# Fused gate, self-attention, cross-attention and MLP layer: the self keys expanded by ScalarE from PSUM, and the self attention's division moved ahead of the first rotation

## The diff under test

POOL's `expand_self` and the tile `kT` are gone. ACT's step `expand_kT` stands where `copy_kT` stood and writes `kself` from the PSUM bank by four copies, each 128x256, scaled by one column of `head_self`. The score products and `weigh_self` wait for `kself_done` in place of `kexp_done` and `kT_copied`. On DVE `divide_self` moves ahead of `rotate1`.

```diff
-        kT = sb("kT", D)
...
-            def expand_self(j, p):
-                after(pool, s_sc[1], j)
-                pool.wait_ge(kT_copied, j + 1)
-                gp.tensor_tensor(kself[:, :].rearrange("p (g h k) -> p g h k", g=4, h=HQ),
-                                 kT[:, :].rearrange("p (g k) -> p g k", g=4).unsqueeze(2).to_broadcast([P, 4, HQ, SEQ]),
-                                 cst[:, CONST["head_self"]].unsqueeze(1).unsqueeze(3).to_broadcast([P, 4, HQ, SEQ]),
-                                 ALU.mult).then_inc(kexp_done, 1)
...
             def body(do):
-                do(expand_self, 2)
                 do(slot_of, 3)
...
-            def copy_kT(j, p):
-                after(act, kexp_done, j)
-                copy(kT[:, :], B[5][:, D:2 * D], qkT_ready, j + 1, kT_copied)
+            def expand_kT(j, p):
+                after(act, s_sc[1], j)
+                act.wait_ge(qkT_ready, j + 1)
+                k_of = B[5][:, D:2 * D].rearrange("p (g k) -> p g k", g=4)
+                head_of = cst[:, CONST["head_self"]]
+                for n in range(HQ):
+                    last = sc.activation(kself[:, :].rearrange("p (g h k) -> p g h k", g=4, h=HQ)[:, :, n, :], k_of, ACT.Copy,
+                                         scale=head_of[:, n:n + 1])
+                last.then_inc(kself_done, 1)
...
                 do(copy_qT, 1)
-                do(copy_kT, 1)
+                do(expand_kT, 1)
...
                 do(split_qkv(0), 0)
+                do(divide_self, 2)
                 do(rotate1, 1)
-                do(divide_self, 2)
                 do(rotate, 1)
...
-                    pe.wait_ge(kexp_done, j + 1)
+                    pe.wait_ge(kself_done, j + 1)
...
-                    pe.wait_ge(kT_copied, j + 1)
+                    pe.wait_ge(kself_done, j + 1)
```

More of the change, by code:

```diff
@@ L213, in build @@
         lpart_done = [sem(f"lpart_done{c}") for c in "qkv"]
-        (qkT_ready, kT_copied, qT_copied, ckv_ready, ckT_copied, cv_copied, pv_ready, rden_done, att_done, attT_ready,
+        (qkT_ready, kself_done, qT_copied, ckv_ready, ckT_copied, cv_copied, pv_ready, rden_done, att_done, attT_ready,
          atthi_done, attlo_done, dense_ready, latt_done, h1_done, ss2_done, v2_done, rstd2_done) = map(sem, (
-             "qkT_ready", "kT_copied", "qT_copied", "ckv_ready", "ckT_copied", "cv_copied", "pv_ready", "rden_done",
+             "qkT_ready", "kself_done", "qT_copied", "ckv_ready", "ckT_copied", "cv_copied", "pv_ready", "rden_done",
              "att_done", "attT_ready", "atthi_done", "attlo_done", "dense_ready", "latt_done", "h1_done",
              "ss2_done", "v2_done", "rstd2_done"))
-        kexp_done = sem("kexp_done")
         s_sc, sub_done, p_done, pT_ready, pT_copied = (two(sem, n) for n in (
```

## The program it belongs to

```python
x = rmsnorm(x + sigmoid(cat(x, mem_ctx) @ W_gate + b) * mem_ctx)      # layer 0
q, k, v = split(where(vm, n(x) @ v_qkv, n(x) @ l_qkv))
q, k = q * cos + rotate_half(q) * sin, k * cos + rotate_half(k) * sin
ctx = softmax(q @ k.T / 4, causal) @ v
h = x + where(vm, ctx @ v_dense, ctx @ l_dense)
h = h + sdpa(n(h) @ cq_w, ck, cv) @ cdense_w                          # ck, cv from the context
out = h + where(vm, mlp_v(n(h)), mlp_l(n(h)))
```

## The kernel as it stood

| | |
|---|---|
| time, median of 3 (lowest to highest) | 895.5 us (895.07 to 895.63) |
| the profiled execution: its own time, and its span | 894.5 us, 892.7 us |
| busy over the span: PE, DVE, ACT, POOL | 92%, 71%, 51%, 56% |
| busy from 100 to 650 us: PE, DVE, ACT, POOL | 521.9, 452.3, 323.2, 315.6 of 550 us |
| granted TensorE clock from 100 to 650 us | 0.99 |
| kself (L472) on POOL | 32 times, mean 1904 ns |
| x (L926) on DVE, 128x256, shortest / median / longest | 475 / 1219 / 1785 ns |
| kT (L585) on ACT, 128x256 | 32 times, median 374 ns |
| l_part (L630) on ACT, 128x256 with a scale column | 96 times, mean 472 ns |

### Profiler output for the unedited kernel

The page is one execution under the profiler, slowest core; times in us unless marked ns, Lnnn a source line. Parts: engine busy times, 40 slices in busy tenths (PEclk is TensorE's granted clock), DMA queues, the critical chain, the costliest instruction groups (busy, mean ns, idle before and its releaser), DMA issues.

```text
span 892.7 us, 23520 instructions
## 1 busy us (share of the span) xinstructions
PE 822.7 (92%) x7263; PEld 679.1 (76%) x7264; DVE 633.2 (71%) x1363; ACT 457.9 (51%) x1269; POOL 499.2 (56%) x1026
## 2 busy tenths in 40 slices
PE   3689999999999999999999999999579999999994
PEld 3457777777777777777777777776469999999994
DVE  3668888888888888888888888887334555445452
ACT  3346665565655656556665566655333344434331
POOL 1445556655566555665556655566146666666652
PEclk9989999999999999999999999999879999999998
DMA  7011111211112111121111211111001111111110
GB/s 219 27 34 47 43 41 42 65 51 41 39 39 65 51 41 39 39 65 51 41 39 39 65 51 41 39 39 32 13 25 38 35 41 37 40 38 39 41 35 17
DMA packets 49981, 40.74 MB, mean 46 GB/s; under 512 B 17728, under 2 KB 47362, under 8 KB 49954
## 3 DMA queue, kind: packets, MB, share of 16 engines
q1 hardware_dynamic: 45730, 31.84, 12.8%
q0 software_dynamic: 4224, 8.56, 3.2%
HBM read 25.14 MB, written 8.55 MB: 38 GB/s over the span
## 4 chain that ended last, share of the span: by engine, by line
PE 71%; DVE 22%; issue 2%; DMA 2%; ACT 1%; SPq 1%; POOL 0%; POOLq 0%; ACTq 0%; DVEq 0%
PE bank L1106 39%; PE bank L1113 13%; DVE x L926 4%; DVE rot L952 4%; PE bank L1240 4%; PE bank L1090 4%; PE bank L1256 4%; PE bank L1304 4%; DVE mx L872 2%; DVE bank L874 2%; DVE l_att L976 2%; DVE qk L937 1%; DVE att L882 1%; PE bank L1237 1%; DVE h L978 1%
## 5 line engine op out<-in xcount | busy, mean ns | idle before, releaser
L463 POOL TENSOR_TENSOR rot<-qk,trig 128x256 f32<-128x256 f32 x64 | 58.7, 937 | 86.9 <-DVE qk L937 86.9
L872 DVE TENSOR_REDUCE mx<-bank 128x8 f32<-128x512 f32 x128 | 87.8, 686 | 8.3 <-PE bank L1240 4.1
L874 DVE TENSOR_TENSOR bank<-bank,mx 128x512 f32<-128x512 f32 x128 | 89.5, 699 | 4.4
L409 POOL TENSOR_TENSOR tick<-nhalf 1x1 f32<-1x1 f32 x261 | 53.7, 206 | 64.9 <-DVE probs L1056 42.1
L1113 PEld LDWEIGHTS bank<-cst,probs 128*128 128x128 f32 x512 | 58.5, 141 | 39.8 <-issue 24.3
L1106 PE MATMUL bank<-mlp_hi,dense_hi 128*128 x264 | 87.5, 334 | 1.3 <-DVE dense_lo L1050 1.1
L481 POOL TENSOR_TENSOR kexp<-ckT,cst 128x1024 f32<-128x1024 f32 x32 | 61.0, 1905 | 44.2 <-PE bank L1304 41.7
L1106 PE MATMUL bank<-qkv_hi,x1hi 128*128 128x512 f32 x192 | 85.6, 446 | 0.0
L1106 PE MATMUL bank<-mlp_lo,dense_hi 128*128 x264 | 84.2, 321 | 0.0
L1113 PE MATMUL bank<-cst,probs 128*128 128x128 f32 x512 | 80.6, 280 | 3.3 <-ACT probs L685 3.0
L417 POOL TENSOR_TENSOR rstd<-v,nhalf 128x1 f32<-128x1 f32 x129 | 72.6, 563 | 10.1
(11 more groups left out here) (221 smaller groups left out, 2435.1 us busy)
## 6 DMA issues: line engine op xcount, KB each, us to landing
xcT<-in_xcT SPq DMA_DIRECT2D x32, 192.0 KB, 2.4
vbd<-v_row SPq DMA_DIRECT2D x128, 34.0 KB, 1.9
mlp_raw<-in_mlp_w SPq DMA_DIRECT2D x32, 134.0 KB, 2.4
xin<-in_x SPq DMA_DIRECT2D x32, 128.0 KB
h_rows<-h SPq DMA_DIRECT2D x32, 128.0 KB, 1.8
vbd<-cv_row SPq DMA_DIRECT2D x128, 18.0 KB
cin<-in_ctx SPq DMA_DIRECT2D x32, 64.0 KB
mlp_lo<-in_qkv_w SPq DMA_DIRECT2D x2, 768.0 KB, 7.7
```

The costliest lines, as they stand in the source:

```text
L409: gp.tensor_tensor(tick[:, n:n + 1], nhalf[0:1, :], nhalf[0:1, :], ALU.add)
L463: gp.tensor_tensor(dst[:, :, lo:lo + HD // 2], src[:, :, hi:hi + HD // 2], trig[:, HD + lo:HD + lo + HD // 2].unsqueeze(1).to_broadcast([P ...
L872: ve.tensor_reduce(ms, s3, AX.X, ALU.max).then_inc(m_done, 1)
L874: ve.tensor_tensor(s3, s3, ms.unsqueeze(2).to_broadcast([P, HH, SEQ]), ALU.subtract).then_inc(done[h], 1)
```

## Timing with the edit

The edit saved 3.1% of the run time.

The changed kernel takes 867.46 us (866.35 to 869.17, 4 runs), against 895.29 us measured beside it: a ratio of 0.969, 95% interval 0.968 to 0.971, so 27.8 us less. The profiled execution has a span of 866.4 us. The MLP stage takes as long as before (from the first gather to the end of the span 245.2 us, 244.9 before), so all of the gain lies in the pipelined loop: the first gather of the MLP starts at 621.20 us in the profiled execution, against 647.81 us before. From one start of the gate scores' product (`scores0`) to the next, over 27 turns, a turn takes 17.74 us on average against 18.58; 32 x 0.84 is 26.8 us. The spans of the two profiled executions differ by 26.3 us, the medians by 27.8 us.

A forecast was written before the change was run, and what follows sets the result against it. The prediction took TensorE to bound the main loop: waits for x (0.31 us) and att (0.25 us) gone, 0.56 us a turn, less about 0.06 us, is 0.5 us, times 32 is 16 us, so 879.5 us, between 872 and 889.

The forecast's parts named there:

- the first delay: DVE's normalisation of x takes 1.30 us against 0.475 us alone, stretched by POOL's product; without it x comes some 0.8 us earlier.
- the two waits: TensorE's waits on DVE in the main loop, 0.31 us for x and 0.25 us for att, 0.56 us a turn together.
- The wait for x: TensorE's wait on DVE's normalisation in the main loop; should go, winning only the 0.31 us a turn that TensorE waited.
- The wait for att: TensorE's second wait on DVE; att ready about 1.2 us sooner, of which TensorE can take 0.25 us a turn.
- The ceiling: TensorE idles about 0.95 us a turn in the main loop (100 to 650 us), most of it two waits on DVE.
- The lost term: ACT's four scaled copies add at most 1.5 us where ACT idles 1.75 us before x1hi; about 0.06 us a turn lost.
- The later first rotation: DVE's first rotation starts 0.7 us later but meets less of POOL's work; rotated keys come at about the same time.
- The slower outcome: POOL's second half blocks the later rotation, ACT's copies delay catthi and x1hi; TensorE waits 0.2 us a turn more: 902 us.

## Review

### Why the prediction was wrong

The forecast was 879.5 us, between 872 and 889; the kernel takes 867.5 us. The direction was right, and so was the cause of the first delay: POOL's product. The gain was more than half again as large as forecast (27.8 us against 16).

**The main cause of the outcome.** In the kernel before, POOL's expansion of the self keys held DVE's normalisation of x: it took 1.2 to 1.3 us in nearly every turn, where it takes 0.476 us alone, and ended 0.28 us after POOL's product, whenever it had started. TensorE waited for it. With the expansion moved to ACT, x takes 0.477 us. With a product of the same size put back on POOL, into a tile nobody reads, and all else of the change kept, x takes 1.62 us, from 200 to 600 us it is the only thing TensorE is listed to wait for, and the kernel takes 895.9 us, as long as the kernel before. A fill of 1.07 us at the same place, which reads nothing from SBUF, leaves x at 0.48 us and gives 869.8 us. The Trainium skill, page "SBUF — State Buffer", section "Who interferes with whom", says that a DVE instruction with two SBUF inputs contends with a GpSimd instruction that reads SBUF and not with one that only writes it. x has two SBUF inputs (fused and the norm weights), and both runs agree with that, though product and fill differ in operation and length too.

**The step that failed: the size of the two waits.** The forecast said that TensorE could win only the 0.31 us a turn that the profile lists as its wait for x, and the 0.25 us that it lists for att, 0.56 us together. Both terms were too small.

- The wait for x was worth 0.54 us a turn. One run had ACT expand the keys and kept DVE's old order, and in it ACT rounded the raw MLP weights later in its turn, so that it no longer waited for their load: the turn shrinks from 18.58 to 18.04 us, and the kernel takes 877.2 us.
- The wait for att was worth 0.38 us a turn: in the changed kernel, which has the division moved as well, the undisturbed turns take 17.66 us.

So the two were worth 0.92 us, not 0.56. The reason stands in TensorE's starts. The profile counts idle time from the modelled end of the product before, while a product that is not held starts ahead of that end. The flip of x starts 1.48 us after the start of the projection ahead of it, 0.16 us before the modelled end of that projection's last products; in the kernel before it started after 2.00 us, a loss of 0.52 us where the row shows 0.35. The flip of att starts 0.44 us after the start of the flips ahead of it, and 0.83 us before the change, a loss of 0.39 us where the row shows 0.23. The Trainium skill, page "TensorE: Matmul & The Clock Gate", section "Step-by-step: what each phase is for", says that the drain of one matmul overlaps the fill of the next. The early starts agree with that in direction; the 0.16 us is taken to a modelled end, so no run here shows how long the overlap itself is.

Comparing every start-to-start spacing of TensorE, over 26 turns of both kernels, leaves no other place for the gain. The spacing ahead of the flip of x shrinks by 0.47 us on average and the one ahead of the flip of att by 0.41 us. In each flip the second of its two products follows the first after 0.11 us in place of 0.17 us, which gives 0.06 us more each. The products behind the flip of att give back 0.07 us. The only other losses are 0.09 us at the products that read p0T. Together that is the 0.84 us a turn that was measured.

**The ceiling was wrong for the same reason.** The forecast put TensorE's idle time at 0.95 us a turn and took two waits to be most of it. That 0.95 us averages the idle end of the loop in: of 28.1 us idle from 100 to 650 us, 13.2 us fall behind 600 us. Over 23 steady turns the idle time was 0.56 us a turn, all of it the two waits, and the turn shrank by 0.84 us, more than all of that idle time: TensorE's busy time fell too, from 18.03 to 17.72 us a turn, as products now start before the modelled end of the one before.

**The lost term was about right by luck.** The forecast took 0.06 us a turn off for the delay by ACT's longer work. ACT's four copies took 1.56 us together, not the 1.9 us reckoned from single durations, and fitted: ACT still idled 0.55 us behind them. What costs is a second loop that was not foreseen: loads on the SyncE queue, ACT's rounding of the raw weights, the square of x1 behind it, POOL's root, the scale and the keys' eviction. With ACT's expansion and DVE's old order it cost 0.20 us a turn (884.5 us, against 877.2 with the rounding later in the turn). In the changed kernel turns take 17.74 us on average against 17.66 at best, 0.08 us, and the chain of waits of a long turn (18.06 us) passes through the same load (2.55 us there) and ends at p0T and the products that read it. That this loop is the cause there was not tried on its own. 0.92 less 0.08 is 0.84 us, times 32 is 26.8 us of the measured 27.8; the profiled executions differ by 26.3 us.

**The two waits were not independent.** The forecast gave each wait its own worth. With the division moved alone and POOL's product left in place, nothing is gained (895.8 against 895.4 us): the wait for x grows from 0.31 to 0.68 us a turn, since POOL's product still holds x to its end. The forecast called TensorE the bound, yet the turn stayed as long (18.55 us, 18.58 before) with one of its two waits gone: TensorE was bound to x's end, and x to POOL's product. With ACT's expansion alone 10.9 us are gained, with both together 27.8 us. Moving the division pays only once x is no longer held.

**What held.** x was forecast to be ready 0.8 us earlier, and takes 0.82 us less in the turn shown. The later first rotation was forecast to meet less of POOL's work, and takes 0.68 us in the median against 1.24; the rotated keys come in time for their flip, although their last sum now waits 0.62 us for POOL. The slower outcome (902 us by a blocked rotation and late evictions) did not come.

### What to carry to other kernels

Size a wait of TensorE by the spacing of starts, from the product before the wait to the product after it, against a place where the same pair runs unhindered; for both waits here the listed idle time was too low (0.31 us for 0.54, 0.25 us for 0.38). Before shortening one of several waits in a turn, follow the loop over the other engines that sets when each wait ends: here shortening the wait for att alone only lengthened the wait for x. A DVE instruction with two SBUF inputs that takes much longer than its shortest sample is a sign to look at what POOL does in that moment.

### What the runs showed of the hardware that was not expected

DVE's x (128x256, two SBUF inputs) ended 0.28 us after the end of POOL's 1.9 us product in 30 of 32 turns of the kernel before (the first two turns did not overlap so), for starts between 0.39 and 0.98 us after the product's: held until the product is done, not slowed in proportion. The held instruction's recorded duration grew with the hold (1.22 us in the median before, 1.62 us with the division moved and POOL's product in place, 1.79 us at most).

A POOL fill of 1.07 us over the same place had no effect on it (0.476 us in the median of 32, 0.488 us at most).

The two products of a 128x256 flip on TensorE start 0.165 to 0.167 us apart in the median where the first had to wait for DVE, and 0.108 to 0.109 us apart where it had not, for x and for att, in the seven kernels measured.

Four ACT copies of 128x256 from PSUM with a scale column, 0.478 us each in the records, took 1.56 us in a row, 0.36 us from one start to the next.
